# Mixture of experts: results in two planes by expert order, the lower plane read back while the last expert's tiles run

**Profiler page.** The page is one execution under the profiler, slowest core; times in us unless marked ns, Lnnn a source line. Parts: engine busy times, 40 slices in busy tenths (PEclk is TensorE's granted clock), DMA queues, the critical chain, the costliest instruction groups (busy, mean ns, idle before and its releaser), DMA issues.

```text
span 718.2 us, 19983 instructions
## 1 busy us (share of the span) xinstructions
PE 652.2 (91%) x5705; PEld 584.0 (81%) x5706; DVE 478.2 (67%) x1551; ACT 411.2 (57%) x1029; POOL 378.5 (53%) x583
## 2 busy tenths in 40 slices
PE   1999999999999999999999999887999999999800
PEld 1889998999899889989998998743899999989700
DVE  5257888888887888888887878784243433333356
ACT  2367777777777767777777777553334444344300
POOL 2356677767676766667676767543133333333300
PEclk9999999999999999999999999999899999999955
DMA  7355611111111121112111110061544444445299
GB/s 187 108 184 189 225 40 46 56 34 41 57 39 34 41 62 34 38 38 62 34 41 44 53 34 21 7 127 51 176 163 165 161 155 158 160 154 166 80 288 325
DMA packets 53955, 73.24 MB, mean 102 GB/s; under 512 B 7588, under 2 KB 33058, under 8 KB 53794
## 3 DMA queue, kind: packets, MB, share of 16 engines
q1 hardware_dynamic: 36274, 46.41, 20.6%
q10 hardware_dynamic: 12576, 15.35, 6.4%
q0 software_dynamic: 5072, 11.08, 4.7%
HBM read 39.43 MB, written 17.78 MB: 80 GB/s over the span
## 4 chain that ended last, share of the span: by engine, by line
PE 90%; DMA 4%; DVE 2%; issue 1%; ACT 1%; ACTq 1%; POOL 1%; SPq 0%; POOLq 0%; DVEq 0%
PE sc L927 15%; PE pa L564 10%; PE pa L914 8%; PE sc L634 6%; PE pm L670 6%; PE pm L701 6%; PE pm L524 5%; PE pm L678 4%; PE pa L718 4%; PE sc L541 4%; DMA pT<-y_d 3%; PE pa L609 3%; PE pa L607 3%; PE pa L608 3%; PE pm L680 2%; PE pa L606 2%
## 5 line engine op out<-in xcount | busy, mean ns | idle before, releaser
L1128 ACT ACTIVATE pT<-pa,b1T 128x128 f32<-128x128 f32 x252 | 72.1, 368 | 106.0 <-PE pa L914 106.0
L1673 POOL DMA_INDIRECT y_d<-vp,kpT x63 | 61.6, 978 | 124.1 <-DVE vp L1522 119.1
L927 PE MATMUL sc<-w,pT 128*128 x504 | 120.5, 383 | 0.2
L927 PEld LDWEIGHTS sc<-w,pT 128*128 128x128 f32 x504 | 91.6, 192 | 11.2 <-issue 0.8
L1517 DVE TENSOR_TENSOR vp<-sc,b 128x256 f32<-128x256 f32 x63 | 26.8, 425 | 97.4 <-PE sc L927 97.4
L1608 POOL TENSOR_SCALAR kx_lo<-k_lo,con 128x112 fp32r<-128x112 f32 x124 | 68.2, 564 | 8.0 <-DVE k_lo L1287 6.9
L914 PEld LDWEIGHTS pa<-pT,w 128*128 128x128 f32 x504 | 67.6, 196 | 4.7 <-issue 0.8
L1599 POOL DMA_INDIRECT rows_d<-row,slots x56 | 55.5, 992 | 29.8 <-issue 24.8
L914 PE MATMUL pa<-pT,w 128*128 128x128 f32 x504 | 68.4, 280 | 1.0 <-DVE pT L1513 0.6
L1207 DVE TENSOR_TENSOR pT<-sc,mx 112x896 f32<-112x896 f32 x60 | 65.5, 1092 | 2.9
L1200 DVE TENSOR_REDUCE mx<-sc 112x8 f32<-112x896 f32 x60 | 64.9, 1082 | 0.5
(11 more groups left out here) (273 smaller groups left out, 1636.0 us busy)
## 6 DMA issues: line engine op xcount, KB each, us to landing
w<-w SPq DMA_DIRECT2D x59, 256.0 KB, 2.4
ctx_in<-in_ctx SPq DMA_DIRECT2D x32, 375.0 KB, 3.2
w<-in_w ACTq DMA_DIRECT2D x4, 2048.0 KB, 10.7
kpT<-rows_d SPq DMA_DIRECT2D x63, 65.0 KB, 1.9
xs<-in_x SPq DMA_DIRECT2D x32, 112.0 KB, 2.0
pT<-y_d SPq DMA_DIRECT2D x8, 448.0 KB, 5.9
out<-xb ACTq DMA_DIRECT2D x16, 224.0 KB, 5.7
rows_d<-zrow SPq DMA_DIRECT2D x8, 260.0 KB, 4.4
```

The lines of the kernel that those rows point to most:

```text
L927: last = mm(pt[:, v1, 0:D], hT[:, v1, f, :], w2[:, bass.ds(e, 1), f, :].rearrange("p o f -> p (o f)"), start=f == 0, stop=f == FC - 1)
L1128: last = a(hT[:, v, f, :], pa[:, v, f * TILE:(f + 1) * TILE], ACT.Gelu, bias=b1T[:, bass.ds(e, 1), f:f + 1].rearrange("p o f -> p (o f)"))
```

**Old kernel.**

| | before |
|---|---|
| time, median of 3 runs | 720.65 us (720.0 to 722.1) |
| the profiled execution's own time | 720.33 us |
| its span, first to last instruction | 718.2 us |
| PE busy | 652.2 us (91%) |
| DVE busy | 478.2 us (67%) |
| ACT busy | 411.2 us (57%) |
| POOL busy | 378.5 us (53%) |
| reads of `y_d`, 16 of 448 KB | 5.1 to 5.9 us to landing (medians) |
| stores of `out`, 16 of 224 KB | 5.7 us to landing (median) |

**Computes.**

```python
x = x + tanh(g_xattn) * xattn(layernorm(x), ctx)              # B, S, D = 32, 112, 256
hs = layernorm(x)
mla_out = attention(hs) @ o_w + o_b
probs = softmax(mla_out @ router_w + router_b)                 # E = 8 experts
topw, topi = top_k(probs, 2)
topw = topw / (topw.sum(-1) + 1e-08)
combine = sum(one_hot(topi, E) * topw[..., None], axis=-2)
h1 = gelu(einsum('bsd,edf->ebsf', mla_out, w1) + b1)           # f = 512
h2 = einsum('ebsf,efd->ebsd', h1, w2) + b2
moe_out = einsum('bse,ebsd->bsd', combine, h2)
return x + tanh(g_ffn) * (hs + 0.3 * moe_out)
```

**Modification.**

`y_d` gets two planes of T = 3584 rows. The result of a token's lower-numbered expert goes to row token, that of the higher-numbered one to row T + token. The destination is computed per token on VectorE: a comparison of the two experts (`swap`; `xo1` and `xo2` fall as the expert's number rises), and a step of +T or -T on the base destination `tok`. No row of the lower plane belongs to expert 7. SyncE waits until the tiles of experts 0 to 6 are scattered (two counts in `table_s`, worked out from `ends` by parity of the tile), and reads the lower plane into 16 separate buffers over tensors that are no longer used. When all scatters have landed it reads the upper plane into the space of `w1`. VectorE adds the lower plane six pairs of batches ahead of the upper one; a pair of batches of one plane is 224 KB.

```diff
@@ -57,9 +58,10 @@
     c[:, C_DESC:C_DESC + E] = E - np.arange(E)
     c[:, C_BASE:C_BASE + E] = CAP * np.arange(E)
     c[:, C_P] = p
-    c[:, C_TOK:C_TOK + 2 * B] = 2 * p[:, None] + (2 * S * np.arange(B)[:, None] + np.arange(2)[None, :]).reshape(1, -1)
+    c[:, C_TOK:C_TOK + 2 * B] = p[:, None] + (S * np.arange(B)[:, None] + T * np.arange(2)[None, :]).reshape(1, -1)
+    c[:, C_STEP:C_STEP + 2] = [T, -T]
     c[:, C_J:C_J + NT] = np.arange(NT)
-    c[:, C_K:C_N] = TILE * np.arange(T // TILE)
+    c[:, C_K:C_STEP] = TILE * np.arange(T // TILE)
     return c
 
 
...
@@ -242,7 +248,13 @@
         yb = free2[:, 0:2 * D].rearrange("p (a n) -> p a n", a=2)
         yt = free2[:, 2 * D:4 * D].rearrange("p (a n) -> p a n", a=2)
 
-        yin = [free2[0:S, 0:4 * D], free3[0:S, 0:4 * D], free1[0:S, 0:4 * D], free1[0:S, 4 * D:8 * D]]
+        flat_ctx = ctx_in[:].rearrange("p a c s -> p (a c s)")
+        flat_vx = vx[:].rearrange("p u h w -> p (u h w)")
+        low = [free1[0:S, 2 * D * k:2 * D * (k + 1)] for k in range(4)] + [flat_ctx[0:S, 2 * D * k:2 * D * (k + 1)] for k in range(2)] \
+            + [flat_vx[:, 2 * D * k:2 * D * (k + 1)] for k in range(3)] \
+            + [t[:].rearrange("p u n -> p (u n)") for t in (xs, x2, xn, hs, att)] + [b1r[0:S, k, :] for k in range(2)]
+        flat_w1 = w1[:].rearrange("p e c f -> p (e c f)")
+        high = [flat_w1[0:S, 2 * D * g:2 * D * (g + 1)] for g in range(B // 2)]
 
 
         sc4 = pb("sc4", [128, SH, 512])
...
@@ -502,13 +519,28 @@
                 stage_expert(t, t % XR)
                 load_tile(t, t % XR)
 
+            sp.wait_ge(s_seven, 2)
+            sp.wait_ge(s_vpb, B)
+            sp.wait_ge(s_ctx_lo, B)
+            sp.wait_ge(s_av, B)
+            sp.wait_ge(s_base, B)
+            sp.wait_ge(s_b1T, 1)
+            done = [sp.value_load(table_s[0:1, u:u + 1], min_val=16 * (T // TILE // 2), max_val=16 * ((NT + 1) // 2)) for u in range(2)]
+            sp.wait_ge(s_started, 1)
+            for u in range(2):
+                sp.wait_ge(s_ysc[u], done[u])
+            for g in range(B // 2):
+                if g >= 4:
+                    sp.wait_ge(s_low[g % 4], 16 * (g // 4))
+                nc.sync.dma_start(low[g].rearrange("p (b n) -> p b n", b=2),
+                                  y_d[2 * S * g:2 * S * (g + 1), :].rearrange("(b p) n -> p b n", b=2)).then_inc(s_low[g % 4], 16)
             for u in range(2):
                 sp.wait_ge(s_ysc[u], 16 * ((NT + 1 - u) // 2))
             for g in range(B // 2):
-                sp.wait_ge(s_ysum, pos(g - 3))
-                nc.sync.dma_start(yin[g % 4].rearrange("p (b n) -> p b n", b=2),
-                                  y_d[4 * S * g:4 * S * (g + 1), :].rearrange("(b p w) n -> p b (w n)", b=2, w=2))\
-                    .then_inc(s_yin[g % 4], 16)
+                if g >= 4:
+                    sp.wait_ge(s_high[g % 4], 16 * (g // 4))
+                nc.sync.dma_start(high[g].rearrange("p (b n) -> p b n", b=2),
+                                  y_d[T + 2 * S * g:T + 2 * S * (g + 1), :].rearrange("(b p) n -> p b n", b=2)).then_inc(s_high[g % 4], 16)
             sp.wait_ge(s_out_d, 16 * (B // 2))
 
 
...
@@ -1303,6 +1335,7 @@
                     dve.wait_ge(s_route, step(R_X2))
                     v.tensor_scalar(oh2[:, w, :], desc, xo2[:, w, :], None, ALU.is_equal).then_inc(s_route, 1)
                     v.tensor_tensor(dsum[:, w, :], zm[:, w, :], m12[:, w, 1:2], ALU.add).then_inc(s_route, 1)
+                    v.tensor_tensor(swap[:, w, :], xo1[:, w, :], xo2[:, w, :], ALU.is_lt).then_inc(s_swap, 1)
                     dve.wait_ge(s_route, step(R_DSUM))
                     v.tensor_tensor(oh[:, w, :], oh1[:, w, :], oh2[:, w, :], ALU.add).then_inc(s_route, 1)
                     v.reciprocal(rdsum[:, w, :], dsum[:, w, :]).then_inc(s_rz, 1)
...
@@ -1311,6 +1344,10 @@
                     v.scalar_tensor_tensor(out=row[:, w, :, C_W], in0=m12[:, w, :], scalar=rdsum[:, w, :],
                                            in1=moe_g[0:S, :].broadcast_to([S, 2]), op0=ALU.mult, op1=ALU.mult)\
                         .then_inc(s_meta, 1)
+                    dve.wait_ge(s_tok, b(3) + 1)
+                    dve.wait_ge(s_swap, b(3) + 1)
+                    v.scalar_tensor_tensor(out=row[:, w, :, C_DST].bitcast(U32), in0=con[0:S, C_STEP:C_STEP + 2],
+                                           scalar=swap[:, w, :], in1=tok[:, w, :], op0=ALU.mult, op1=ALU.add).then_inc(s_dst, 1)
                 if static and i == 1:
                     dve.wait_ge(s_fold, 7)
                     v.tensor_tensor(rbf[:], sc4[0:S, 0, 0:E], rb[:], ALU.add).then_inc(s_fold, 1)
...
@@ -1493,6 +1535,17 @@
             dve.wait_ge(s_turn, 1)
             v.tensor_copy(table_e[:], pa[0:1, 0, 0:NT]).then_inc(s_table, 1)
             v.tensor_scalar(table_r[:], pa[0:1, 0, 128:128 + NT], end[0:1, 0:1], None, ALU.add).then_inc(s_table, 1)
+            dve.wait_ge(s_ends, 1)
+            v.tensor_scalar(part_t[:, 0:1], ends[0:1, E - 2:E - 1], 0.5, -0.25, ALU.mult, ALU.add).then_inc(s_half, 1)
+            dve.wait_ge(s_half, 1)
+            v.tensor_scalar(part_t[:, 1:2], part_t[:, 0:1], float(2 ** 23), None, ALU.add).then_inc(s_half, 1)
+            dve.wait_ge(s_half, 2)
+            v.tensor_scalar(part_t[:, 2:3], part_t[:, 1:2], -float(2 ** 23), None, ALU.add).then_inc(s_half, 1)
+            dve.wait_ge(s_half, 3)
+            v.tensor_tensor(part_t[:, 3:4], ends[0:1, E - 2:E - 1], part_t[:, 2:3], ALU.subtract).then_inc(s_half, 1)
+            v.tensor_scalar(table_s[:, 1:2], part_t[:, 2:3], 16.0, None, ALU.mult).then_inc(s_seven, 1)
+            dve.wait_ge(s_half, 4)
+            v.tensor_scalar(table_s[:, 0:1], part_t[:, 3:4], 16.0, None, ALU.mult).then_inc(s_seven, 1)
             dve.wait_ge(s_bias, 3)
             v.tensor_copy(b1T[:].rearrange("p (r j) f -> p r j f", r=2),
                           sc4[:, 0:2, :].rearrange("p r (f j k) -> p r j f k", f=FC, j=4)[:, :, :, :, 0]).then_inc(s_b1T, 1)
...
@@ -1523,13 +1576,19 @@
 
             tile_pipeline(dve, tiles)
 
-            for g in range(B // 2):
-                yv = yin[g % 4].rearrange("p (b n) -> p b n", b=2)
+            def add(g, plane, loaded, done):
+
                 x = xb[:, 2 * g:2 * g + 2, :]
-                dve.wait_ge(s_yin[g % 4], 16 * (g // 4 + 1))
-                v.tensor_tensor(x, x, yv[:, :, 0:D], ALU.add).then_inc(s_y1, 1)
-                dve.wait_ge(s_y1, g + 1)
-                v.tensor_tensor(x, x, yv[:, :, D:2 * D], ALU.add).then_inc(s_ysum, 1)
+                dve.wait_ge(loaded[g % 4], 16 * (g // 4 + 1))
+                v.tensor_tensor(x, x, plane[g].rearrange("p (b n) -> p b n", b=2), ALU.add).then_inc(done, 1)
+
+            LEAD = 6
+            for g in range(B // 2 + LEAD):
+                if g < B // 2:
+                    add(g, low, s_low, s_y1)
+                if g >= LEAD:
+                    dve.wait_ge(s_y1, g - LEAD + 1)
+                    add(g - LEAD, high, s_high, s_ysum)
 
 
         @block.gpsimd
...
@@ -1555,9 +1614,8 @@
                     g.tensor_copy(row[:, w, :, 0:LAT],
                                   ao[:, w, :, :].rearrange("p h d -> p (h d)").unsqueeze(1).broadcast_to([S, 2, LAT]))\
                         .then_inc(s_row, 1)
-                    g.tensor_copy(row[:, w, :, C_DST:C_DST + 1].bitcast(U32),
-                                  (con[0:S, C_TOK + 2 * b(3):C_TOK + 2 * b(3) + 2] if static
-                                   else con[0:S, bass.ds(2 * b(3) + C_TOK, 2)]).unsqueeze(2)).then_inc(s_tok, 1)
+                    g.tensor_copy(tok[:, w, :], con[0:S, C_TOK + 2 * b(3):C_TOK + 2 * b(3) + 2] if static
+                                  else con[0:S, bass.ds(2 * b(3) + C_TOK, 2)]).then_inc(s_tok, 1)
                 if live(1):
                     n0 = held(pool, b(1) + 1)
                     pool.wait_ge(s_started, 1)
...
@@ -1594,7 +1652,7 @@
                     pool.wait_ge(s_slots, n0)
                     pool.wait_ge(s_meta, n0)
                     pool.wait_ge(s_row, n0)
-                    pool.wait_ge(s_tok, n0)
+                    pool.wait_ge(s_dst, n0)
                     for k in range(2):
                         g.indirect_dma_start(rows_d[:, :], bass.IndirectOffsetOnAxis(ap=slots[:, w, k:k + 1], axis=0),
                                              row[:, w, k, :], None).then_inc(s_scat[w], 16)
...
```

More of the change, by code:

```diff
@@ L45 @@
 C_K = C_J + NT
-C_N = C_K + T // TILE
+C_STEP = C_K + T // TILE
+C_N = C_STEP + 2
 def constants():
@@ L193, in flamingo_block @@
         row = sb("row", [S, 2, 2, ROW])
+        tok = sb("tok", [S, 2, 2])
+        swap = sb("swap", [S, 2, 1])
         lg = sb("lg", [S, 2, E])
@@ L237, in flamingo_block @@
         table_r = sb("table_r", [1, NT], I32)
+        table_s = sb("table_s", [1, 2], I32)
+        part_t = sb("part_t", [1, 4])
         xt = free3[:, 0:XR * ROW].rearrange("p (a n) -> p a n", a=XR)
@@ L332, in flamingo_block @@
```

(16 more changed lines are left out.)

**Estimate beforehand.** TensorE was taken to set the pace until the last 34 us, transfers after that. The tail's 25.1 instead of 34.5 us gave -9.3; scatter delay (0 to 1) and VectorE (at most 0.5) left -8.7: 712.0 us, range 708.0 to 716.5.

**After the run.** The kernel now needs 1.0% less time.

The kernel takes 713.23 us with the change (median of 4 runs, 711.77 to 714.42) and 721.38 us before it (4 runs, 720.0 to 722.81): ratio 0.990, 95% interval 0.9881 to 0.992. The profiled execution took 714.42 us, the slowest of the four; its span is 712.6 us against 718.2. The 5.6 us between the spans have two parts: the upper plane's reads, which must wait for the last scatter, start 4.6 us later than the first read did before, and what follows their start is 10.2 us shorter. Between the medians the gain is larger, 8.2 us: the profiled execution before was about 1 us under its median (720.33 us), the one after about 1 us over its own (714.42 us).

A forecast was written before the change was run, and what follows sets the result against it.

The forecast's parts named there:

- half of the read back leaves the tail: In the last 34 us, bound by transfers, the change takes 3.67 MB out of 11.01 MB read and written.
- Length of the tail: After the last scatter: 7.34 MB in 18.8 us plus 6.3 us for landing, rise and last store, 25.1 instead of 34.5.
- The low reads delay the last scatters, estimated at 0 to 1 us: During the last tiles, early lower-plane reads hold up scatters that hold the tiles' buffers, costing 0 to 1 us.
- 3.67 MB at 290 to 390 GB/s take 9 to 13 us: Lower-plane reads, behind the last tile load on the SP queue, would take 9 to 13 us at that rate.
- they fit: The lower-plane reads would finish within the 14 us between the last tile load's issue and the last scatter's landing.
- The smaller packets cost nothing: In the DMA transfers, packets of half the size cost nothing, judged by stores' and reads' engine shares for their bytes.
- The two operations added to VectorE's routing: In the routing phase, two small VectorE operations per batch would cost 0.5 us at most in all.
- strongest case against itself: In routing, two VectorE additions delay every batch by 0.35 us, 11 us over 32 batches, giving 723 us; slower 0.04.
- VectorE's pace: In the tail, additions at 0.72 us each, from near 687.5 us, end with the last store at 709.1 us.
- the forecast's net of -8.7 us: Whole kernel: the tail's -9.3 us less the costs named against it, giving 712.0 us.

**Why the prediction was right, and where a step of it was not.**

The prediction said 712.0 us (708.0 to 716.5), faster; measured were 713.23 us, 8.2 us below the 721.38 us before.

- **Main cause: half of the read back leaves the tail.** The prediction took 3.67 of the 11.01 MB out of the time after the last scatter. This is shown by moving only the reads: with the lower plane's reads held until all scatters had landed, everything else of the change kept, the kernel took 724.51 us (721.04 us before, on the same chip), so starting them during the last tiles is worth about 11 us. The two planes by themselves bring nothing; in that order they cost 3.5 us.
- **Length of the tail: nearly right.** Predicted were 25.1 us instead of 34.5 from the first read that follows the last scatter to the end; the profile shows 24.3 (688.31 to 712.6 us). It was 24.3 to 25.4 us in every kernel with two planes that was run, measured from the first read of the upper plane. When that read can start sets the end.
- **"The low reads delay the last scatters, estimated at 0 to 1 us": missed.** The upper plane's first read came at 688.31 us, 4.6 us later than the first read before (683.72 us). With the lower reads left out it came at 684.14 us and the kernel took 709.77 us, so the reads cost 3 to 4 us. A scatter landed in 2.08 us before and in 4.0 and 4.2 us beside up to four reads; with two reads in flight one took 3.3 us, with eight 7.13 us. A tile's result buffer is free only when the scatter two tiles earlier has landed, so the delay comes in twice: once in the tiles, once at the end. From the start of the last scatter with real rows, that of tile 59, to the landing of the last scatter of all passed 9.0 us before, 9.0 with the reads held back, 9.3 with them left out, 11.8 with the change and 13.8 with eight reads in flight.
- The Trainium skill, page "DMA: Bandwidth & Descriptors", section "Anatomy of one DMA — SWDGE (gpsimd) path", gives such a transfer about 2.0 us of fixed time; the 2.08 us of a scatter that moved nothing agrees when the queues are idle. Its section "Queues, rings and completion order" lets each DMA engine take turns between its queues, packet by packet. If the turns alone set the wait, going from four reads in flight to eight would not matter; the 4 us with four and 7.13 us with eight say that it does here. What else sets it was not tried.
- **Part of the 4.6 us is not the reads'.** In the profiled execution tile 59 was already 1.8 us late when the reads began: TensorE paused from 670.6 to 672.3 us, first for a load of a tile's rows that took 4.0 us to land instead of 2.0, and the first early read was issued only at 672.08 us. The other 2.8 us arose beside the reads. With the lower reads held back the same load took 3.7 us and tile 59 was 1.3 us late too, so the pause needs no early reads; with them left out, with two in flight and with packets of 2 KB there was none. Why that load is late in some executions stays open. So of the 3 to 4 us between the kernels with and without the reads, 2.8 us are shown line by line, and the rest is not assigned.
- **"3.67 MB at 290 to 390 GB/s take 9 to 13 us": missed.** They moved at 247 GB/s from 672 to 684 us and were issued over 13.3 us, after a start 2.2 us behind the last tile load (669.89 us, and 672.08 us for the first lower read). The 390 GB/s was the rate of reads and stores together. Reads alone moved 291 GB/s in the kernel before (685 to 689 us, reads of 448 KB in packets of 2 KB), but those of 224 KB in packets of 1 KB only 255 GB/s with nothing beside them. More in flight (247 GB/s with eight) or packets of 2 KB (264 GB/s) did not change it much. So the early reads were still running when the last scatter was issued, at 684.08 us, and "they fit" was wrong.
- **The smaller packets cost nothing: right as far as tried.** Doubling those of the lower plane brought the kernel to 0.9901 of its time before, against 0.990 with 1 KB everywhere. In the tail, from 692 to 706 us, the reads of the upper plane took 58.5% of the engines for 2.71 MB and the stores 46.2% for 2.14 MB, the same for each MB; doubling the upper plane's packets was not tried.
- **The two operations added to VectorE's routing: right.** The prediction's strongest case against itself, 0.35 us lost in every batch, did not come: TensorE was busy 408.14 of 410 us (408.13 before), and the tiles' first scatter started at 512.80 us instead of 512.34. Even these 0.46 us are not shown to be the change's, as with the same routing that scatter started between 510.44 and 512.80 us in the six kernels profiled.
- **VectorE's pace: a little too slow.** The prediction took 0.72 us per addition; where neighbours do not depend on each other they start 0.60 us apart (691.21, 691.82 us), which leaves the transfers as the limit at the end, each of the last five additions waiting 0.36 to 0.96 us for its read.

That the forecast's net of -8.7 us met -8.2 us between the medians is in part luck. Without the delay from the reads the prediction's terms make -9.2 us (with 0.5 for its 0 to 1), and the kernel without the lower reads gained 11.3 us (721.04 to 709.77); the reads' delay, 3 to 4 us instead of 0 to 1, took back what was forecast too small. The profiled executions show the miss in full: their spans differ by 5.6 us, 3.1 less than forecast. The terms were also added up loosely: 34.5 less 25.1 is 9.4 where 9.3 was carried on, and -8.7 counts only 0.6 us against the gain, of up to 1.5 that were named.

**What to carry to other kernels.**

Reading early what is finished pays when the end of the kernel is bound by transfers, but it must be priced against the small transfers that the remaining work waits for: look for the buffer they hold and for their time to land. Take the rate for reads from a stretch that has only reads; a rate of reads and stores together promises too much. How many reads are in flight is a size to choose: here with two the upper plane's reads had to wait for the lower ones (718.06 us), four gave 713.23, and eight held the scatters up (715.8). And compare the lengths of stretches between two profiled executions rather than their clock times: here two of them, with the same code up to that point, reached the first scatter of the tiles at 510.44 and 512.80 us.

**What was not expected of the hardware.**

A scatter whose rows are all skipped still takes 2.08 us to land alone, and 4.21 us beside up to four reads of 224 KB, though it moves no data. Reads from `y_d` alone kept the DMA engines 0.91 busy at 255 GB/s in pieces of 224 KB and 0.99 busy at 291 GB/s in pieces of 448 KB, while reads and stores mixed gave 378 to 391 GB/s.
